# Starting 16 of layer 0's 28 units on the first 29 embedding fields, with the last ten gathers spread between them

## What was changed

The fields fall into three parts (0 to 16, 17 to 28, 29 to 38), each turned to `et` by itself, on rows that begin at 0, 64 and 96. The chunk with few pairs moves from place 5 to place 3, so that the 16 units of chunks 0 to 3 need only fields 0 to 28; they are summed ahead of the third part's turn. Units 0 to 3 are no longer split: their squares go to TensorE as one full fp32 product each. Ten gathers (fields 29 to 38) each wait for a turn, a sum or a unit of TensorE. All dummy products but the first eight are dropped, the corrections move behind unit 3, and the high parts of units 4 to 7 go to VectorE and ScalarE. The load of the top layers' weights waits for the sums of unit 16, where it waited for those of unit 0. The places in the host's pair matrix follow the rows of `et`; this and VectorE's `et_out`, which changes as ScalarE's does, are left out below.

```diff
 EAGER = 2
+PACED_BY_TURN = {29: 2, 30: 4, 33: 8}
+PACED_BY_SUM = {31: 1, 32: 3}
+PACED_BY_UNIT = {34: 1, 35: 2, 36: 3, 37: 4, 38: 5}
 KEPT = 3
...
 CHUNKS = 7
-PARTS = ((0, SMALL), (SMALL, 33), (33, 37), (37, FIELDS))
+PARTS = ((0, SMALL), (SMALL, 29), (29, FIELDS))
+PART_ROW = (0, 64, 96)
+ROWS_TO = [row + 2 * (last - first) for (first, last), row in zip(PARTS, PART_ROW)]
+ROWS = ROWS_TO[-1]
+FIELD_ROW = [row + 2 * f for (first, last), row in zip(PARTS, PART_ROW) for f in range(last - first)]
 SQUARES = CHUNKS - 1
-STACK = CHUNKS - 2
+STACK = 3
 STACK_STEP = 32
 STACK_ROWS = 3 * STACK_STEP
 GROUPS, GROUP_D = 4, D // 4
-ROWS = 2 * FIELDS
 PIECES = COLS // BANK
-UNITS = [(c, q) for c in range(CHUNKS) if c != STACK for q in range(PIECES)]
-for q in range(PIECES):
-    UNITS.insert(UNITS.index((2, PIECES - 2)) + 1 + 4 * q, (STACK, q))
+UNITS = [(c, q) for c in (0, 1) for q in range(PIECES)]
+UNITS += [(2, 0), (2, 1), (STACK, 0), (2, 2), (STACK, 1), (STACK, 2), (2, 3), (STACK, 3)]
+EARLY = len(UNITS)
+UNITS += [(c, q) for c in range(STACK + 1, CHUNKS) for q in range(PIECES)]
+WHOLE = PIECES
 LAST_OF = [UNITS.index((CHUNKS - 1, q)) for q in range(PIECES)]
 LEAD = 4
 RING = 7
-FIX_AFTER = 3
-ECOLS_AT = (6, 10)
-EDIAG_AT, EDIAG_EVERY = 7, 2
-DVE_HIGH = (0,)
-ACT_HIGH = (2, 4, 23, 25, 27)
+ECOLS_AT = (17, 19)
+EDIAG_AT, EDIAG_EVERY = 17, 1
+DVE_HIGH = (4, 6)
+ACT_HIGH = (5, 7, 25, 27)
 BLOCK_B = P // D
...
             return units.index(u) + 1
-    return sum(v not in DVE_HIGH + ACT_HIGH for v in range(u + 1))
+    return sum(v not in DVE_HIGH + ACT_HIGH for v in range(WHOLE, u + 1))
 def cin_tower(nc, ids, consts, small_tables, w0_pack, top_pack, tables, out):
...
         pick_ps = [tr_ps[1], sum_ps[0], sum_ps[1], x1_ps[0], x1_ps[1]]
-        turn_ps = [*tr_ps, *sum_ps]
-        corr_ps = x1_ps[3]
+        turn_ps = [*tr_ps, *tr_ps]
+        corr_ps = tr_ps[1]
         ecol_ps = tr_ps
...
             sp.dma_start(w0_in[:, :], w0_pack).then_inc(w0_loaded, 16)
-            sp.wait_ge(sum_full, 1)
+            sp.wait_ge(sum_full, EARLY + 1)
             sp.dma_start(top_in[:, :], top_pack).then_inc(top_loaded, 16)
...
                         pool.wait_ge(pick_full, f - SMALL - EAGER)
+                    if f in PACED_BY_TURN:
+                        pool.wait_ge(tr_full, PACED_BY_TURN[f])
+                    if f in PACED_BY_SUM:
+                        pool.wait_ge(sum_full, PACED_BY_SUM[f])
+                    if f in PACED_BY_UNIT:
+                        pool.wait_ge(unit_done, PACED_BY_UNIT[f])
                     nc.gpsimd.indirect_dma_start(raw[:, f, :], None, tables[f - SMALL],
                                                  bass.IndirectOffsetOnAxis(ids_sb[:, f:f + 1], 0)
                                                  ).then_inc(gathered[n], 16)
-            for u in range(len(UNITS)):
+            for u in range(WHOLE, len(UNITS)):
                 if u in DVE_HIGH + ACT_HIGH:
...
                         mm.then_inc(pick_full, 1)
-            def turn(k):
-                pe.wait_ge(ident_ready, 2)
-                pe.wait_ge(emb_high, len(PARTS))
-                pe.wait_ge(emb_low, len(PARTS))
+            def turn(n, k):
+                if k == 0:
+                    pe.wait_ge(ident_ready, 2)
+                    pe.wait_ge(emb_high, n + 1)
+                    pe.wait_ge(emb_low, n + 1)
+                if (n, k) == (len(PARTS) - 1, 1):
+                    pe.wait_ge(w0_fixed, 1)
+                if k >= 2:
+                    pe.wait_ge(et_act if k % 2 == 0 else et_dve, 2 * n + 1)
+                first, last = PARTS[n]
                 for j in range(GROUP_D):
-                    mm = nc.tensor.matmul(turn_ps[k][0:ROWS, j * B:(j + 1) * B], emb[:, :, k * GROUP_D + j],
-                                          ident_r[:, :], start=True, stop=True)
+                    mm = nc.tensor.matmul(turn_ps[k][0:2 * (last - first), j * B:(j + 1) * B],
+                                          emb[:, 2 * first:2 * last, k * GROUP_D + j], ident_r[:, :],
+                                          start=True, stop=True)
                 mm.then_inc(tr_full, 1)
             def pair_sums(u):
                 c, q = UNITS[u]
+                part = 0 if c == 0 else 1 if u < EARLY else 2
+                if u in (0, WHOLE, EARLY):
+                    pe.wait_ge(et_act, 2 * part + 2)
+                    pe.wait_ge(et_dve, 2 * part + 2)
                 if u == 0:
                     pe.wait_ge(pairs_ready, 1)
-                    pe.wait_ge(et_act, 2)
-                    pe.wait_ge(et_dve, 2)
                 if u >= 2:
                     pe.wait_ge(squared, u - 1)
-                nc.tensor.matmul(sum_ps[u % 2][:, :], pairs_sb[:, c * P:(c + 1) * P], et[:, q * BANK:(q + 1) * BANK],
-                                 start=True, stop=True).then_inc(sum_full, 1)
+                rows = ROWS_TO[max(part, 1)]
+                nc.tensor.matmul(sum_ps[u % 2][:, :], pairs_sb[0:rows, c * P:(c + 1) * P],
+                                 et[0:rows, q * BANK:(q + 1) * BANK], start=True, stop=True).then_inc(sum_full, 1)
             def unit(u):
                 c, q = UNITS[u]
-                first, last = c == 0, c == CHUNKS - 1
-                if c == 0 and q == 0:
+                last = c == CHUNKS - 1
+                if u < WHOLE:
+                    if u == 0:
+                        pe.wait_ge(w0_sum, 1)
+                    pe.wait_ge(squared, u + 1)
+                    nc.tensor.matmul(x1_ps[q][:, :], w0[:, c, :], sq[u % RING][:, :], start=True, stop=False
+                                     ).then_inc(unit_done, 1)
+                    return
+                if u == WHOLE:
                     pe.wait_ge(w0_low, 1)
-                if c == 0 and q == PIECES - 1:
-                    pe.wait_ge(w0_fixed, 1)
                 if c == SQUARES and q == 0:
-                    pe.wait_ge(w0_low, 2)
+                    pe.wait_ge(w0_low, 4)
+                if (c, q) == (STACK, 0):
+                    pe.wait_ge(w0_low, 3)
                 if c == STACK:
-                    pe.wait_ge(low_ready, u + 1)
+                    pe.wait_ge(low_ready, u - WHOLE + 1)
                     nc.tensor.matmul(x1_ps[q][:, :], w0h[0:STACK_ROWS, c, :], sq_h[u % RING][0:STACK_ROWS, :],
                                      start=False, stop=False).then_inc(unit_done, 1)
                     return
                 pe.wait_ge(high_by(u), high_count(u))
-                nc.tensor.matmul(x1_ps[q][:, :], w0h[:, c, :], sq_h[u % RING][:, :], start=first, stop=False)
+                nc.tensor.matmul(x1_ps[q][:, :], w0h[:, c, :], sq_h[u % RING][:, :], start=False, stop=False)
                 nc.tensor.matmul(x1_ps[q][:, :], w0l[:, c, :], sq_h[u % RING][:, :], start=False, stop=False)
-                pe.wait_ge(low_ready, u + 1)
+                pe.wait_ge(low_ready, u - WHOLE + 1)
                 nc.tensor.matmul(x1_ps[q][:, :], w0h[:, c, :], sq_l[u % RING][:, :], start=False, stop=last
                                  ).then_inc(unit_done, 1)
             def corrections():
-                pe.wait_ge(w0_sum, 1)
-                pe.wait_ge(hi_hot_act, HI_BANKS - DVE_HIS)
                 for c in range(CHUNKS):
...
             pe.wait_ge(zeros_ready, 1)
-            warm_up(WARM_UPS[0])
+            warm_up(WARM_UPS)
             small_lookup()
+            for k in range(GROUPS):
+                turn(0, k)
+            pair_sums(0)
+            pair_sums(1)
+            turn(1, 0)
+            pair_sums(2)
+            turn(1, 1)
+            pair_sums(3)
+            turn(1, 2)
+            turn(1, 3)
+            for u in range(WHOLE):
+                unit(u)
+                pair_sums(WHOLE + u)
             corrections()
-            for n in (1, 2):
-                pe.wait_ge(gathered[n], 16 * len(gathers(n)))
-                warm_up(WARM_UPS[n])
-            for k in range(GROUPS):
-                turn(k)
-                warm_up(WARM_UPS[3])
-            warm_up(WARM_UPS[4])
-            for u in range(len(UNITS)):
+            for u in range(2 * WHOLE, EARLY - 1):
                 pair_sums(u)
-                if u in (1, 2):
-                    warm_up(WARM_UPS[5])
-                if u >= LEAD:
+                unit(u - LEAD)
+            turn(2, 0)
+            turn(2, 1)
+            pair_sums(EARLY - 1)
+            unit(EARLY - 1 - LEAD)
+            turn(2, 2)
+            turn(2, 3)
+            unit(EARLY - LEAD)
+            unit(EARLY - LEAD + 1)
+            for u in range(EARLY, len(UNITS)):
+                pair_sums(u)
+                if u >= EARLY + 2:
                     unit(u - LEAD)
...
                 nc.scalar.copy(emb_parts[:, 0, fields, :], raw[:, fields, :]).then_inc(emb_high, 1)
-            def et_out(k):
-                act.wait_ge(tr_full, k + 1)
-                dst, src = et_group(k)
+            def et_out(n, k):
+                act.wait_ge(tr_full, n * GROUPS + k + 1)
```

(81 more changed lines are left out.)

## The program it belongs to

```python
e = stack([tbl_f[ids[:, f]] for f in range(39)], axis=1)   # (1024, 39, 16)
x, outs = e, []
for W in (W0, W1):                                         # the two layers, 128 outputs each
    inter = (x[:, :, None, :] * e[:, None, :, :]).reshape(B, -1, 16)
    x = einsum("bid,hi->bhd", inter, W)
    outs.append(x.sum(-1))
z = concatenate(outs, -1)                                  # (1024, 256)
h = concatenate([z, dense_ctx], 1)
h = maximum(h @ W_top1 + b_top1, 0)
h = maximum(h @ W_top2 + b_top2, 0)
y = h @ W_top3
```

## Baseline

| what | us |
|---|---|
| time, median of 3 runs | 95.54 |
| the profiled execution's own time | 95.78 |
| span of its slowest core | 93.7 |
| TensorE busy (dummy products among it) | 75.0 |
| VectorE busy | 50.7 |
| GpSimd busy | 41.9 |
| ScalarE busy | 36.4 |

### One profiled run, no edit

The page is one execution under the profiler, slowest core; times in us unless marked ns, Lnnn a source line. Parts: engine busy times, 40 slices in busy tenths (PEclk is TensorE's granted clock), DMA queues, the critical chain, the costliest instruction groups (busy, mean ns, idle before and its releaser), DMA issues.

```text
span 93.7 us, 1178 instructions; the slowest of 8 cores (91.3 to 93.7 us)
## 1 busy us (share of the span) xinstructions
PE 75.0 (80%) x447; PEld 55.0 (59%) x447; DVE 50.7 (54%) x79; ACT 36.4 (39%) x71; POOL 41.9 (45%) x48
## 2 busy tenths in 40 slices
PE   4959900029109998999999999989999989999981
PEld 1258900028003346637888887656487869999970
DVE  5377997264001000547799599999975971000231
ACT  5108000431001012379584888988756361000220
POOL 0267745787778840035687879994200000000000
PEclk9999996555555699999999999999999999999999
DMA  1995497100011000067989700000000000000000
GB/s 39 145 209 196 65 277 302 33 7 4 7 7 14 7 7 0 0 144 263 381 266 328 276 26 3 7 0 0 0 0 0 0 0 7 0 0 0 0 0 0
DMA packets 1719, 7.08 MB, mean 76 GB/s; under 512 B 593, under 2 KB 1074, under 8 KB 1458
## 3 DMA queue, kind: packets, MB, share of 16 engines
q1 hardware_dynamic: 866, 6.76, 24.6%
q0 software_dynamic: 704, 0.18, 2.3%
q10 hardware_dynamic: 144, 0.07, 0.4%
HBM read 7.01 MB, written 0.00 MB: 75 GB/s over the span
## 4 chain that ended last, share of the span: by engine, by line
PE 43%; POOL 21%; DVE 17%; issue 8%; DMA 6%; ACT 2%; another core or an unknown queue 2%; DVEq 0%
POOL raw L287 20%; DVE sq_l L639 11%; PE x_ps L458 10%; PE sum_ps L343 4%; DMA ids_sb<-ids 3%; PE tr_ps L406 3%; PE x_ps L364 3%; DVE sq_h L636 3%; PE x_ps L361 3%; PE x_ps L300 3%; PE x_ps L362 2%; PE x_ps L388 2%; DMA raw<-table,ids_sb 2%; PE sum_ps L471 2%; PE tr_ps L380 2%
## 5 line engine op out<-in xcount | busy, mean ns | idle before, releaser
L287 POOL DMA_INDIRECT raw<-table,ids_sb x22 | 22.0, 999 | 11.5 <-issue 5.1
L294 POOL CAST sq_h<-sq 128x512 fp32r<-128x512 f32 x22 | 19.7, 917 | 12.5 <-ACT sq L500 12.1
L639 DVE TENSOR_TENSOR sq_l<-sq,sq_h 128x512 fp32r<-128x512 f32 x24 | 20.6, 908 | 2.0 <-POOL sq_h L294 1.8
L300 PE MATMUL x_ps<-zeros 128*128 128x512 bf16 x44 | 14.5, 479 | 5.6 <-DMA raw<-table,ids_sb 4.4
L500 ACT ACTIVATE sq<-sum_ps 128x512 f32<-128x512 f32 x28 | 16.3, 597 | 6.2 <-PE sum_ps L343 6.0
L300 PEld LDWEIGHTS x_ps<-zeros 128*128 128x128 bf16 x44 | 4.7, 117 | 12.4 <-DMA raw<-table,ids_sb 4.8
L343 PE MATMUL sum_ps<-et,pairs_sb 78*128 78x512 f32 x28 | 11.6, 421 | 0.0
L372 PE MATMUL x_ps<-w,w_in 128*39 128x128 f32 x14 | 3.2, 422 | 8.8 <-DVE w L658 8.8
L364 PE MATMUL x_ps<-sq_l,w0h 128*128 128x512 f32 x24 | 10.1, 421 | 0.1
L361 PE MATMUL x_ps<-sq_h,w0h 128*128 128x512 f32 x24 | 9.7, 403 | 0.0
L362 PE MATMUL x_ps<-sq_h,w0l 128*128 128x512 f32 x24 | 9.5, 395 | 0.0
(11 more groups left out here) (90 smaller groups left out, 101.2 us busy)
## 6 DMA issues: line engine op xcount, KB each, us to landing
top_in<-top_pack SPq DMA_DIRECT2D x1, 3844.0 KB, 15.4
w_in<-w_pack SPq DMA_DIRECT2D x1, 1500.5 KB
small_sb<-small_tables SPq DMA_DIRECT2D x1, 496.0 KB
small_sb<-small_tables SPq DMA_DIRECT2D x1, 480.0 KB
raw<-table,ids_sb POOLq DMA_INDIRECT x22
small_sb<-small_tables SPq DMA_DIRECT2D x1, 256.0 KB, 4.1
consts_sb<-consts ACTq DMA_DIRECT2D x1, 72.5 KB, 3.0
ids_sb<-ids SPq DMA_DIRECT2D x1, 19.5 KB, 3.2
```

The source lines that it names most:

```text
L287: nc.gpsimd.indirect_dma_start(raw[:, f, :], None, tables[f - SMALL], bass.IndirectOffsetOnAxis(ids_sb[:, f:f + 1], 0)).then_inc(gathered[ ...
L294: nc.gpsimd.tensor_copy(sq_h[u % RING][:, :], sq[u % RING][:, :]).then_inc(high_pool, 1)
L300: nc.tensor.matmul(x1_ps[2][:, :], zeros[:, 0:P], zeros[:, :], start=True, stop=True)
L639: nc.vector.tensor_tensor(sq_l[u % RING][:, :], sq[u % RING][:, :], sq_h[u % RING][:, :].bitcast(F32), ALU.subtract).then_inc(low_ready, 1)
```

## Timing with the edit

The edit saved 3.0% of the run time.

| | before | after |
|---|---|---|
| time, us, medians of 4 runs | 95.48 (95.33 to 96.5) | 92.81 (92.21 to 93.23) |
| ratio, 95% interval | | 0.9702 (0.9604 to 0.9799) |
| the profiled execution's own time / span | 95.78 / 93.7 | 92.77 / 91.0 |
| last gather issued, slowest core | 32.99 | 37.54 |
| third product of unit 24, slowest core | 66.79 | 64.23 |

The kernel became 2.7 us faster, less than half of what was forecast. The first thing to look at is the list of cores: each core's span and its mean granted TensorE clock.

What follows compares the result with a forecast made beforehand. Bound first by GpSimd's gathers until 33.9 us, then by VectorE's low parts beside GpSimd's casts, about 1.0 us a unit. Unit 24 moves from 66.79 to 60.7 us, the rest unchanged: about 6 us less, 89.4 us, between 86.0 and 94.0.

Steps and rivals of the forecast that it cites:

- took the units forward with the early start: Layer 0: units 0 to 15 move ahead of the last gathers, the rest unchanged, about 6 us less in all.
- the end of unit 4: Unit 4, which the last gather now waits for, was to end at 39 us.
- the last gather 6 us later than before: GpSimd's last gather, waiting for unit 4, was to be issued 6 us later than at 32.99 us.
- Turns, sums and copies: From the first split at 19.03 us: eight turns, four sums and the copies between, about 11.5 us, an estimate.
- The full fp32 products: Units 0 to 3: each product of 512 columns takes about 1.8 us at half clock, half that once it rises.
- the low part of unit 8: VectorE, done with units 4 to 7, was to start unit 8's low part by about 41 us.
- seventeen low parts at 1.0 us: VectorE's low parts from unit 8 on, at 1.0 us each, were to set the pace up to unit 24.
- 2.5 us for the third part's split and copies: The last part's split and copies were to add 2.5 us to the low parts before unit 24.
- unit 24 at 60.7 us: Low parts plus the last part's split and copies bring unit 24 to 60.7 us, against 66.79 before.
- Its other side: Without warm-ups, half clock through unit 15, twelve later early units near 2 us each, 97 us; any slower result had 0.09.

## Review

### Why the prediction was right in direction and wrong in size

The main cause of the measured outcome: the change starts layer 0 beside the last gathers, which is worth more than 6 us, and TensorE's own waits later in that layer let its clock fall to half, which takes 4.2 us back. 95.48 us became 92.81; with only thirteen dummy products put into those waits the clock stayed up and the time was 88.62.

- The forecast took the units forward with the early start and left the rest as it was. This was right. When, with the dummies in and the pacing of the gathers out, the first sums were held back until the last gather had landed, they began 9.4 to 11.9 us later than the 23.65 us of the slowest core with the dummies alone, and the kernel took 100.44 us, 11.8 more than 88.62. Behind unit 24 nothing changed: from its third product to the end of the span it was 93.7 - 66.79 = 26.9 us before and 91.0 - 64.23 = 26.8 after.
- It put the end of unit 4 at 39 us and the last gather 6 us later than before. This was nearly right: the gather went out at 37.54 us, 4.5 us later than the 32.99 of before. Turns, sums and copies had been put at 11.5 us, which was 2 us too long; they took 9.6 us, from the first split at 19.16 to the end of the last copy at 28.73. The full fp32 products were sized well at 1.8 us (the first took 2.01, at the half clock), although the row that this came from holds seven corrections with two records each, not 14: with 14 it would have given 0.9.
- It let VectorE begin the low part of unit 8 at about 41 us. It began at 39.14.
- It then added seventeen low parts at 1.0 us and 2.5 us for the third part's split and copies, and had unit 24 at 60.7 us (the terms as written give 60.5). This is the step that failed. It took VectorE's pace for granted and put at nothing what TensorE loses while VectorE is behind. From 40 to 49 us TensorE worked 6.67 of 9 us, waiting for low parts; then its clock was 0.51 for ten microseconds, and a unit took TensorE 1.70 us, more than VectorE's 1.0. Unit 24 came at 64.23. With thirteen dummies in the waits the clock stayed at 1.00, and unit 24 came at 60.20.
- That 60.20 lies so near to the forecast's 60.7, and 88.62 us to its 89.4, is partly luck. VectorE was at unit 8 at 39.36 us in that run, 1.6 us ahead of the forecast, and needed 20.8 us from there where 19.5 had been put. And from 49 us on it was not VectorE that set the pace: TensorE was full at 0.94 us a unit.
- Its other side, that without the dropped dummy products the half clock would last through unit 15 and the time be 97 us, had the right mechanism in the wrong place. The clock rose to 1.00 by 35 us, behind the first full fp32 products, and fell again at about 49 us, for units 14 to 18. The prediction tied the clock to the dummies at the start and put the later stage at the full clock only. Before the change TensorE had been full there, at 5.00 of 5.00 us from 45 to 50 us, with all 28 units in one row. The change cuts that row in two, with the third part's split, turns and copies between. That this cut, and not the pace of the low parts alone, makes TensorE wait is read from the order of the work and was not tested apart.

The load of the top weights, which the change moved beside this stage, was a rival cause of the clock's fall. The runs speak against it: with the load put back to the first sums the clock dropped to 0.50 with the DMA engines idle, and the time was 92.64 us.

The Trainium skill, "TensorE: Matmul & The Clock Gate", section "A second HAM failure mode: psum-queue depth-cycling", tells of a bf16 kernel in which TensorE idles briefly between groups of products so often that its clock swings between its two levels. The trace agrees in that the waits were short, the longest from 40 to 49 us being 1.52 us, and the clock then went from 1.00 (2.4 GHz) to 0.50 (1.2 GHz); here the products are fp32, and the clock fell once in this stage.

### What to carry to other kernels

When work is cut in two so that a part can start early, look at the seam: an engine that was always full may wait there for the first time, and if its clock falls, as TensorE's did here, the price comes behind the seam and not in it. Price every stage behind a new wait at both clocks, and let the list of cores show whether the slowest one has lost its clock. A few dummy products in the waits are a cheap test, and here also the cure: thirteen of them won 4.2 us (92.81 to 88.62).

### What was not expected of the hardware

- Cores with the same busy time differed. From 36 to 48 us TensorE was busy 10.27 of 12 us on core 1, whose clock stayed at 1.00, and 10.25 on core 2, whose clock then fell to 0.50. Which cores lose it changed from one execution to the next; in each of five executions at least four of the eight did (mean clock below 0.87), and the slowest core was one of them.
- With gathers issued back to back beside the early work, VectorE and ScalarE stood for 11.3 and 9.7 us on one core, waiting for something that the profile doesn't name, and the kernel took 100.86 us; with ten waits between the gathers it took 92.81. What held them is open.
